# Half of a graph mix as three fp32r products, with a rearranged prologue and end

### Which function is being tuned?

```python
# x: 32 x 64 frames, 75 vertices, 3 channels
def _layer(x, A, W, b, g, be, m, v, relu):        # three of them: 3 -> 128 -> 128 -> 64 channels
    x = jnp.einsum('btvc,co->btvo', x, W)
    x = jnp.einsum('uv,btvo->btuo', A, x)          # A mixes the 75 vertices of a frame
    x = (x + b - m) * (g * jax.lax.rsqrt(v + EPS)) + be
    return jax.nn.relu(x) if relu else x
h = mean of the third layer over the 75 vertices   # 2048 tokens of 64 channels
h = h + mamba_block(layernorm(h))                  # 64 channels, MLP of 256
h = attention_and_experts(h)                       # 4 heads, 8 experts of 170, the best 2 weighted
```

### What was edited?

The first four of the eight mix products of a step become three fp32r products each: high part of the features by high part of `A`, high by low, low by high. ScalarE writes the high part (relu with rounding to fp32r) and the whole relu of the other half, VectorE subtracts the high part from the relu to make the low part. `A`'s parts are made once. Where such a product would start at an odd column of the bank, it is one column wider at both ends. The prologue is rearranged: `x` is loaded from ScalarE's queue, the first parameters come in smaller loads, the first feature store is in two halves, layer 0's weights are folded with fewer operations, and idle bf16 matmuls run on TensorE while it waits. The query and key products take all 128 rows with a zero half. In the last pair of tiles the last four blocks are done for one tile first, and the last tile but one is stored from ScalarE's queue. A few pieces of the second group move by one or two steps.

```diff
 def mix(par, free=None):
+                    pad = at % 2 if v == 0 else 0
+                    cols = slice(b % 2 * VW2 + 1 - pad, b % 2 * VW2 + 1 + 2 * V + pad)
+                    to = g_ps[:, v, at - pad:at + 2 * V + pad]
+                    if v == 0:
+                        pe.matmul(to, h1_high[:, par, k, :], mix_h[:, cols], start=first, stop=False, ...)
+                        pe.matmul(to, h1_high[:, par, k, :], mix_l[:, cols], start=False, stop=False, ...)
+                        mm = pe.matmul(to, h1_low[:, par, k, :], mix_h[:, cols], start=False, stop=last, ...)
+                    else:
+                        mm = pe.matmul(to, h1[:, par, k, :], g("mix", BR)[:, cols], start=first, stop=last, ...)
-                    mm = pe.matmul(g_ps[:, v, at:at + 2 * V], h1[:, par, b, :],
-                                   g("mix", BR)[:, b % 2 * 2 * V:(b % 2 + 1) * 2 * V], ...)
...
 # ScalarE
             def h1_relu(k, par):
                 act.wait_ge(h1_summed, 2 * k + 1)
-                act.activation(h1[:, par, 0:BLOCKS // 2, :], h1_ps[:, 0, :], ACT.Relu).then_inc(h1_ready[0], 1)
+                act.activation(h1_high[:, par, :, :], h1_ps[:, 0, :], ACT.Relu).then_inc(h1_rounded, 1)
+                act.wait_ge(h1_summed, 2 * k + 2)
+                act.activation(h1[:, par, :, :], h1_ps[:, 1, :], ACT.Relu).then_inc(h1_ready, 1)
 # VectorE
             def h1_relu(k, par):
-                dve.wait_ge(h1_summed, 2 * k + 2)
-                dve.tensor_scalar(h1[:, par, BLOCKS // 2:, :], h1_ps[:, 1, :], 0.0, None, ALU.max
-                                  ).then_inc(h1_ready[1], 1)
+                dve.wait_ge(h1_rounded, k + 1)
+                dve.scalar_tensor_tensor(out=h1_low[:, par, :, :], in0=h1_ps[:, 0, :], scalar=0.0,
+                                         in1=h1_high[:, par, :, :].bitcast(F32),
+                                         op0=ALU.max, op1=ALU.subtract).then_inc(h1_split, 1)
...
 # TensorE, prologue
+            pe.wait_ge(idle_ready, 1)
+            keep_running(22)                     # bf16 128 x 128 by 128 columns, zeros
+            pe.wait_ge(at_loaded, 16)
             gx_sums(0)
+            keep_running(50)
             pe.wait_ge(gcn_rest_loaded, 16)
             pe.matmul(ps[:, 0, 0:V], g("mean_v", V), g("a", V), ...)
-            for _ in range(4):
-                pe.matmul(ps[:, 6, :], g("w0"), g("bn0")[:, 0:512], start=True, stop=True)
             pe.wait_ge(w0_ready, 1)
+            pe.wait_ge(first_stored, 16)
+            keep_running(64)
             pe.wait_ge(rows_loaded[0], LOADS)
             layer0(0)
+            keep_running(12)
...
 # TensorE, end
+                    if done < MOE_BLOCKS - LAG:
+                        down(done)
...
+            for t in range(CHUNK):
+                for block in range(MOE_BLOCKS - LAG, MOE_BLOCKS):
+                    down(block, (t,))
```

More of the change, by code:

```diff
@@ L58 @@
 BR = TRIO // 2 + 1
+VW2 = 2 * V + 2
 BLOCKS = 2 * SF // 3
@@ L74 @@
 CT = CHUNK * P
-WARM_START = 4
+WARM = (22, 50, 64, 12)
 NG = TILES // GT
@@ L126 @@
     residual=111, scale_twice=115, turn_tokens=116, tokens_high=117, tokens_low=117, router=118, logits=119,
-    router_exp=120, first=120, second=122, gates=123)
+    router_exp=120, first=120, second=124, gates=125)
 THIRD_GROUP = dict(
@@ L200, in offsets @@
     return out, at
-GCN_PARTS = [("at", V), ("w0", C1), ("bn0", 5 * C1), ("bn1", 5), ("bn2", 5 * C), ("bias_row", 1), ("part", 3),
-             ("a", V), ("mean_v", P), ("mix", 2 * 2 * V), ("w1", C1), ("w2", C), ("ident", P)]
-FIRST = "a"
+GCN_PARTS = [("at", V), ("w0", C1), ("w0_less", C1), ("w0_more", C1), ("bn0", 2 * C1), ("part", 2),
+             ("bn1", 5), ("bn2", 5 * C), ("a", V), ("mean_v", P), ("mix", 2 * VW2), ("w1", C1), ("w2", C), ("ident", P)]
+FIRST, REST_FROM = "w0", "bn1"
 TAIL_PARTS = [("bd_xc", P), ("bd_z", P), ("bd_out", P), ("bd_fc1", FFB * P), ("bd_fc2", FFB * P),
-              ("bd_wo", P), ("wq", P), ("wk", P), ("wv", 2 * NKV * HD), ("router", NE),
+              ("bd_wo", P), ("wq", 2 * P), ("wk", 2 * P), ("wv", 2 * NKV * HD), ("router", NE),
               ("fc2_b", C), ("ln1_w", 1), ("ln1_b", 1), ("conv_w", 3), ("conv_b", 1), ("ssm_b", 8),
@@ L266, in program @@
         w0_b = sb("w0_b", [P, C1], BF16)
[L267 to L268 removed]
+        idle = sb("idle", [P, C1], BF16)
+        idle_root = sb("idle_root", [P, 1])
         at = 2 * BLOCKS * C1
[L270 removed]
+        h1 = buf_1[0:BR, 0:at // 2].rearrange("v (b k c) -> v b k c", b=2, c=C1)
         h2, h2w = (buf_1[:, at + n * 4 * HALF:at + (n + 1) * 4 * HALF].rearrange("p (b n) -> p b n", b=2)
@@ L273, in program @@
         sums = buf_1[:, at + 8 * HALF:at + 8 * HALF + SUMS]
+        w0s, w0_t = h2w[0:XR, 0, 0:C1], h2w[0:XR, 0, C1:2 * C1]
+        w0_p = h2w[0:XR, 1, 0:C1].bitcast(BF16).rearrange("v (a c) -> v a c", a=2)
         gh, gl = (buf_r[:, n * 4 * HALF:(n + 1) * 4 * HALF].rearrange("p (b n) -> p b n", b=2) for n in range(2))
+        h1_low = sb("h1_low", [BR, 2, BLOCKS // 2, C1], F32R)
+        f_r = sb("f_r", [P, TILES * P], F32R)
+        h1_high = f_r[0:BR, TILES * P - BLOCKS * C1:].rearrange("v (b k c) -> v b k c", b=2, c=C1)
+        mix_h = sb("mix_h", [BR, 2 * VW2], F32R)
+        mix_l = sb("mix_l", [BR, 2 * VW2], F32R)
         w1g_h = sb("w1g_h", [P, C1], F32R)
@@ L357, in program @@
         h1_summed = sem("h1_summed")
-        h1_ready = [sem("h1_ready_a"), sem("h1_ready_b")]
+        h1_rounded, h1_split = sem("h1_rounded"), sem("h1_split")
+        h1_ready = sem("h1_ready")
+        mix_high, mix_low = sem("mix_high"), sem("mix_low")
         g_summed, g_ready = sem("g_summed"), sem("g_ready")
@@ L409, in program, with load_rows @@
         block = ctx.enter_context(nc.Block())
+        def load_rows(engine, part, half):
+            n, row = 3 - part, (0, 3, 5)[part] * CIN
+            engine.dma_start(gxr[row:row + n * CIN, half, :],
+                             gx_rows[part:part + 1, :, half * GF // 2:(half + 1) * GF // 2, :]
+                             .rearrange("p c f v -> p c (f v)").to_broadcast([n, CIN, GF // 2 * V])
+                             ).then_inc(rows_loaded[half], 16)
         @block.sync
         def _(sp):
[L413 to L416, removed]
+            first, rest = GCN_AT[FIRST][0], GCN_AT[REST_FROM][0]
+            sp.dma_start(gcn_sb[0:V, 0:first], gcn[0:V, 0:first]).then_inc(at_loaded, 16)
+            sp.dma_start(gcn_sb[0:XR, first:rest], gcn[0:XR, first:rest]).then_inc(gcn_loaded, 16)
+            sp.dma_start(gcn_sb[:, rest:], gcn[:, rest:]).then_inc(gcn_rest_loaded, 16)
             for j in range(GTILES):
@@ L422, in _ @@
                         sp.wait_ge(rows_loaded[half], LOADS * j)
-                sp.dma_start(gx_rows.rearrange("p c f v -> f (p c) v"),
-                             gx_parts[:].rearrange("f p c v -> f (p c) v")).then_inc(rows_stored, 16)
-                if j == 0:
+                if j:
+                    sp.dma_start(gx_rows.rearrange("p c f v -> f (p c) v"),
+                                 gx_parts[:].rearrange("f p c v -> f (p c) v")).then_inc(rows_stored, 16)
+                else:
+                    for half, stored_half in enumerate((first_stored, rows_stored)):
+                        frames = slice(half * GF // 2, (half + 1) * GF // 2)
+                        sp.dma_start(gx_rows[:, :, frames, :].rearrange("p c f v -> f (p c) v"),
+                                     gx_parts[frames].rearrange("f p c v -> f (p c) v")).then_inc(stored_half, 16)
                     sp.wait_ge(ones_ready, 1)
@@ L429, in _ @@
                     sp.dma_start(x_tile[:], x[(j + 1) * V:(j + 2) * V, :]).then_inc(x_loaded, 16)
-                sp.wait_ge(rows_stored, 16 * (j + 1))
+                if j:
+                    sp.wait_ge(rows_stored, 16 * (j + 1))
                 for half in range(2):
@@ L434, in _ @@
                         continue
+                    if j == 0:
+                        sp.wait_ge((first_stored, rows_stored)[half], 16)
                     if j:
                         sp.wait_ge(h1_summed, 2 * (STEPS * (j - 1) + STEPS // 2 * (half + 1)))
-                    row = 0
                     for part in range(3):
[L440 to L445, removed]
+                        if (j, half, part) == (0, 0, 1):
+                            continue
+                        load_rows(sp, part, half)
                 if j == 0:
@@ L453, in _ @@
                              y_tok[:, tiles, :]).then_inc(stored, 16)
-            for tile, ready, n in ((TILES - 1, last_ready, 1), (TILES - 2, out_ready, CHUNKS)):
-                sp.wait_ge(ready, n)
-                sp.dma_start(out.rearrange("(j p) c -> p j c", p=P)[:, tile, :], y_tok[:, tile, :]).then_inc(stored, 16)
+            sp.wait_ge(last_ready, 1)
+            sp.dma_start(out.rearrange("(j p) c -> p j c", p=P)[:, TILES - 1, :],
+                         y_tok[:, TILES - 1, :]).then_inc(stored, 16)
```

(156 more changed lines are left out.)

45 lines of the change are left out of this document (16 added, 29 removed).

### Where does the old version spend its time?

One profiled execution on the slowest core, in us unless ns is written; L12 is line 12 of the kernel. 1 busy time (PEld: TensorE's weight loads), 2 busy tenths in 40 slices (PEclk: granted clock), 3 DMA queues, 4 the chain that ended last, 5 costly groups with the idle time before them and its releaser, 6 DMA issues.

```text
span 850.3 us, 17245 instructions
## 1 busy us (share of the span) xinstructions
PE 824.0 (97%) x6592; PEld 777.0 (91%) x6592; DVE 654.6 (77%) x1125; ACT 567.8 (67%) x941; POOL 477.1 (56%) x721
## 2 busy tenths in 40 slices
PE   4999999999999999999999999999999999999997
PEld 3999999999999999999998999889999998899897
DVE  5678777778879778688789778768876878876566
ACT  2667676776677766776786767667766676645643
POOL 2355555657856566556755657446566754464233
PEclk8999999999999999999999999999999999999999
DMA  4201001101101001001010010000100100000000
GB/s 140 106 13 22 16 7 22 19 4 23 23 3 23 18 7 24 12 13 21 4 24 17 8 23 12 14 17 7 24 12 13 23 2 14 1 5 4 8 4 10
DMA packets 25294, 16.21 MB, mean 19 GB/s; under 512 B 22290, under 2 KB 23940, under 8 KB 24970
## 3 DMA queue, kind: packets, MB, share of 16 engines
q1 hardware_dynamic: 25226, 15.29, 7.4%
HBM read 11.91 MB, written 3.38 MB: 18 GB/s over the span
## 4 chain that ended last, share of the span: by engine, by line
PE 87%; DVE 7%; ACT 3%; issue 1%; DMA 1%; SPq 0%; DVEq 0%
PE ps L492 41%; PE ps L478 9%; PE ps L501 7%; PE ps L503 7%; PE ps L502 7%; PE ps L863 3%; PE ps L848 2%; PE ps L849 1%; PE ps L467 1%; PE ps L679 1%; DVE buf L1653 1%; PE ps L640 1%; DVE buf_r L1342 1%; PE ps L618 1%; PE ps L626 1%
## 5 line engine op out<-in xcount | busy, mean ns | idle before, releaser
L1112 POOL TENSOR_TENSOR buf<-buf,mean_a 128x300 f32<-128x300 f32 x510 | 382.7, 779 | 281.9 <-ACT buf L908 277.2
L492 PE MATMUL ps<-gcn_sb,buf 113*128 113x150 f32 x2736 | 391.0, 295 | 3.9 <-DVE buf_r L1342 2.9
L492 PEld LDWEIGHTS ps<-gcn_sb,buf 113*128 113x128 f32 x2736 | 361.1, 190 | 5.0 <-DVE buf_r L1342 3.8
L898 ACT ACTIVATE buf_r<-ps 128x450 fp32r<-128x450 f32 x342 | 185.9, 548 | 111.3 <-PE ps L492 111.1
L1342 DVE TENSOR_TENSOR buf_r<-ps,buf_r 128x450 fp32r<-128x450 f32 x342 | 209.4, 623 | 53.8 <-ACT buf_r L898 52.5
L908 ACT ACTIVATE buf<-ps,c,bn_t 128x900 f32<-128x900 f32 x171 | 188.4, 1102 | 86.9 <-PE ps L503 86.5
L1347 DVE TENSOR_SCALAR buf<-ps 113x512 f32<-113x512 f32 x171 | 117.8, 689 | 91.7 <-PE ps L478 90.2
L1367 DVE TENSOR_REDUCE buf<-buf 128x12 f32<-128x900 f32 (+1 forms) x171 | 184.7, 1080 | 1.2 <-POOL buf L1112 1.0
L501 PE MATMUL ps<-buf_r,w1g_h 128*128 128x450 f32 x342 | 142.7, 417 | 0.0
L503 PE MATMUL ps<-buf_r,w1g_l 128*128 128x450 f32 x342 | 125.4, 367 | 0.0
L502 PE MATMUL ps<-buf_r,w1g_h 128*128 128x450 f32 x342 | 125.1, 366 | 0.0
(11 more groups left out here) (178 smaller groups left out, 622.3 us busy)
## 6 DMA issues: line engine op xcount, KB each, us to landing
gx_rows<-gx_parts SPq DMA_DIRECT2D x22, 126.6 KB, 3.6
buf_g<-gx_rows SPq DMA_DIRECT2D x43, 63.3 KB
moe_sb<-moe SPq DMA_DIRECT2D x1, 2064.0 KB, 12.3
x_tile<-x SPq DMA_DIRECT2D x22, 84.4 KB, 3.4
buf_g<-gx_rows SPq DMA_DIRECT2D x43, 42.2 KB
tail_sb<-tail SPq DMA_DIRECT2D x1, 1269.5 KB, 7.8
buf_g<-gx_rows SPq DMA_DIRECT2D x43, 21.1 KB
gcn_sb<-gcn SPq DMA_DIRECT2D x1, 586.0 KB, 3.8
```

The source lines that it names most:

```text
L492: mm = pe.matmul(g_ps[:, v, at:at + 2 * V], h1[:, par, b, :], g("mix", BR)[:, b % 2 * 2 * V:(b % 2 + 1) * 2 * V], start=(k == 0), stop=(k ...
L898: act.activation(gh[:, par, v * HALF:(v + 1) * HALF], g_ps[:, v, :], ACT.Copy).then_inc(g_high, 1)
L1112: a = pool.tensor_tensor(split(h2w[:, par, :], SF)[:, cols, :], split(h2[:, par, :], SF)[:, cols, :], mean_a[:].rearrange("p (a v) -> p a ...
```

### How long did it take before?

| what | before |
| --- | --- |
| time, median of 3 runs | 853.7 us (852.01 to 853.96) |
| the profiled execution: its time, its span | 852.2 us, 850.3 us |
| granted TensorE clock, mean | 0.995 |
| TensorE busy, matmuls / weight loads | 824.0 us (97%) / 777.0 us (91%) |
| VectorE, ScalarE, GpSimd busy | 654.6, 567.8, 477.1 us |
| share of TensorE in the chain that ended last | 87% |
| relu of layer 0, half each: ScalarE L902, VectorE L1347 | 589 ns, 689 ns each |
| mix L492, in the chain that ended last | 41% of the span |

### What happened to the run time?

Run time went up by 5.5%.

The changed kernel takes 900.0 us (899.8 to 901.4) against 853.6 us (852.0 to 854.0): 46.4 us more, a ratio of 1.055 with a 95% interval of 1.053 to 1.057. The profiled execution has a span of 898.1 us, where that of before had 850.3 us.

The account below looks back on a forecast made before the run. TensorE was taken to set the pace where the change acts. From 853.7 us, 25 us were added for the longer steps and 5 us taken off for prologue and end, giving 873 us, range 850 to 893.

Parts of the forecast that it names:

- A load does not shrink, about 0.8 ns a column: TensorE's fp32r weight loads in the mix: 188 ns for 128 columns, about 105 ns of it growing with columns, not overlapping.
- 8 records or 1.13 us removed: First network's mix, each step: four of eight float32 blocks go, their records taken as 141 ns apart.
- The 12 products 1.27 us, a step 0.14 us longer, 25 us in all: Mix on TensorE: new one-pass products about 106 ns apart replace 1.13 us of records, over 171 steps.
- ScalarE and VectorE fit into a longer step: Each step: VectorE's split replaces a 689 ns operation with a like one, ScalarE gains about 0.59 us; no added time.
- Prologue and end 5 us: Gain before and after the steps: 2.6 us from the clock, perhaps 2 us from waits and a copy, 0.7 us split end.
- the 2.6 us that were put on the clock: Prologue: layer 0 (1.09 us) and first mix (4.34 us) run warm, at about half and 2.27 us.
- The way to the other side: Mix: loads hide behind passes, products about 76 ns apart, a step loses 0.21 us, about 812 us; chance of faster 0.26.

### Why the prediction had the side right and the size wrong

The forecast was 873 us, with a range of 850 to 893; 900.0 us was measured. That the products are paced by their loads, and so the side, was right; the size of the mix, before and after, was not.

**Main cause.** The mix is slower because each of the twelve one-pass products waits for a weight load of its own. Half the moving columns in eight of the twelve left the span at 897.7 us against 898.1; half the weight columns in the same eight took the time from 900.0 to 853.2 us, or from 46.4 us above before to 0.9 us (852.3 us beside these last runs); with the twelve products replaced by four float32 ones, and the other engines' new work kept, it was 853.8 us, 1.5 us above. So the products are 44.9 us of the 46.4. The products come 112 ns apart, and so do their loads; with half the moving columns the loads still start 0.11 us apart. A float32 product of these operands makes two records, each with one load of the same size, and the records come 126 ns apart. That is 0.84 ns a column of 150, nearly twice the 0.46 ns of the one-pass products with 450 columns (205 ns), so about two passes by this estimate. It is longer than the load's pace of 111 to 112 ns, so there the load can hide behind the passes.

**"A load does not shrink, about 0.8 ns a column."** Right. The load lasts 192 ns with 128 columns and, with the weights of the corrections cut to half, 138 ns with 64: 54 ns for 64 columns, 0.84 ns each, hence by estimate 107 ns for 128, near the 111 to 112 ns between products. The Trainium skill, "TensorE: Matmul & The Clock Gate", section "LDWEIGHTS (loading the stationary operand)", gives a load about its number of columns divided by 1.2, in ns, so by estimate 107 ns for 128 columns; this trace agrees for fp32r weights, by their pace of 111 to 112 ns. It does not agree for bf16 weights: layer 0's loads of 113 columns would take 94 ns by the same estimate, and its eight products, with a load each, came 56 ns apart (0.45 us). The same section states that the number of columns counts and not the contraction dimension; this trace agrees, with 192 ns for a load of 113 rows in the mix and 188 ns for one of 128 rows in the next layer.

**"8 records or 1.13 us removed."** This step failed. The row of 2.27 us for 16 records was divided by 16, but its duration contains the tail of the last record. By their starts the records come 126 ns apart, so the half of the mix that went was worth 1.005 us. In the same working the last 20 records of the expert products were put at 109 ns by their starts; that row's 2.34 us divided by 20 would have given 117 ns.

**"The 12 products 1.27 us, a step 0.14 us longer, 25 us in all."** Mis-sized. They take 1.38 us: 0.15 us for the first and 112 ns for each of the others. The half of the mix grew by 0.375 us and not by 0.14. The float32 half and layer 0 gave back about 0.075 us, so the step grew by 0.30 us, at 171 steps 51 us in place of 25. These 26 us are nearly all of the 27 us between the forecast and the result.

**"ScalarE and VectorE fit into a longer step."** Nearly right for the step as it came out, and not for a shorter one. In the changed kernel TensorE's waits at the start of the mix for VectorE's low part of the features mixed before come to 3.5 us, against 2.9 us in the kernel before. With the new work of both engines kept and the products put back to float32, so with a shorter step, that wait was 7.5 us, in 12 steps, and the kernel took 853.8 us; with their work put back too, it was 1.2 us, in 4 steps, and the kernel took 840.7 us. That is 13.1 us, 11.1 of them in the written-out steps. In program order ScalarE's relu of the other half comes before its rounding of the mixed features, from which VectorE makes that low part; that this order makes the wait was not tested.

**"Prologue and end 5 us."** Near for these two places, but the later steps were put at nothing. With the mix put back alone the kernel was 11.6 us faster than before: 5.7 us by step 3, 0.5 more in the loop, about 5 in the written-out steps (where pieces were moved and the query and key products widened, which were not run apart), and 0.5 at the end. Of the 5.7 us, 2.5 lie between the starts of the first and the second layer 0 (6.1 us before, 3.6 us then), near the 2.6 us that were put on the clock; the idle matmuls were not taken out alone. In the changed kernel only 3.6 us are seen at step 3, since its first two mixes wait for ScalarE and VectorE one after the other, and are longer themselves.

**The way to the other side**, loads hidden behind the passes with products 76 ns apart, did not happen at 128 weight columns. With 64 columns the gaps did fall to about 0.07 us.

Put together, as distances from the kernel before: -11.6 us for the other parts, +13.1 for the other engines' work on the mix, +44.9 for the twelve products, which is the +46.4 measured. The split holds in this order of adding the parts; the products without the work of the other engines can't run. In the changed kernel itself the longer step hides most of that work: the 0.30 us by which a step grew is what the starts of the products and of their neighbours add up to.

### What carries over to other kernels?

Before a float32 matmul is split into several one-pass products, compare the pass with the load of its stationary operand: here a 128-column fp32r load paced the products at 112 ns, and a pass of 150 columns was too short to hide it, while the 450-column products of the next layer, with the same loads, came 205 ns apart, the same before and after. Count what is removed by the distance between starts, not by the durations in a row, which contain the last record's tail. And when a change bundles several parts, put back one of them alone: here a gain of 11.6 us was hidden in a net loss of 46.4.

### What did the runs show of the hardware that was not expected?

With only 76 moving columns in two of three products, the gaps between the products of a block changed from 0.11, 0.11, 0.11 to 0.15, 0.07, 0.11 us, and their sum stayed at 0.33 us; the starts of the loads stayed 0.11 us apart. With 64 weight columns in the same two products, the start of the next load came 0.10 to 0.11 us after that of a load of 128 columns and 0.07 to 0.08 us after one of 64, and the long gap of 0.11 us between products stood behind the product with 128 columns and not before it. A single gap between two products did not tell the cost here; the sum over a block and the starts of the loads did.
